# Weighing two heads with one product per value tile

**Trace summary.** The page is one execution under the profiler, slowest core; times in us unless marked ns, Lnnn a source line. Parts: engine busy times, 40 slices in busy tenths (PEclk is TensorE's granted clock), DMA queues, the critical chain, the costliest instruction groups (busy, mean ns, idle before and its releaser), DMA issues.

```text
span 367.3 us, 7062 instructions
## 1 busy us (share of the span) xinstructions
PE 298.0 (81%) x2054; PEld 254.8 (69%) x2056; DVE 237.5 (65%) x869; ACT 226.0 (62%) x617; POOL 187.4 (51%) x192
## 2 busy tenths in 40 slices
PE   8897999899999899999989999999885034566640
PEld 3576988888888788888888898898774023244430
DVE  3667578754568786576878756686736554187890
ACT  3878998788687878868787886878692110210000
POOL 4556677677368656466865645685700206100054
PEclk9999999999999999999999999999999555589975
DMA  7991060632000000000000000000000002400011
GB/s 246 381 338 37 3 114 3 114 60 58 2 0 3 1 2 1 0 0 0 0 0 0 0 2 3 0 4 0 2 1 1 0 0 80 156 2 1 0 43 71
DMA packets 6250, 15.85 MB, mean 43 GB/s; under 512 B 784, under 2 KB 3024, under 8 KB 6224
## 3 DMA queue, kind: packets, MB, share of 16 engines
q0 software_dynamic: 2192, 7.15, 8.4%
q1 hardware_dynamic: 3184, 7.36, 5.6%
q10 hardware_dynamic: 848, 1.03, 0.9%
HBM read 17.60 MB, written 2.13 MB: 54 GB/s over the span
## 4 chain that ended last, share of the span: by engine, by line
PE 41%; DVE 21%; ACT 16%; issue 12%; DMA 4%; POOL 3%; DVEq 2%; SPq 0%; ACTq 0%
PE banks L974 8%; PE banks L1009 7%; PE banks L991 5%; ACT pp L429 4%; PE banks L1020 3%; PE banks L980 3%; PE banks L1010 3%; ACT qs L385 3%; PE banks L989 3%; ACT oT_hi L378 2%; DVE pp L509 2%; DMA experts<-in_wq_dram 2%; PE banks L1000 2%; POOL scratch_rows L355 2%; PE banks L967 2%
## 5 line engine op out<-in xcount | busy, mean ns | idle before, releaser
L278 POOL TENSOR_TENSOR qs<-qs,tab_sb 128x512 f32<-128x512 f32 (+1 forms) x48 | 53.8, 1120 | 42.3 <-ACT qs L385 42.3
L1009 PE MATMUL banks<-pp,values 128*128 128x256 f32 x128 | 40.7, 400 | 7.9 <-ACT pp L429 6.4
L281 POOL TENSOR_TENSOR qs<-qs 128x512 f32<-128x512 f32 x32 | 41.6, 1300 | 9.4 <-DVE qs L509 5.2
L384 ACT ACTIVATE qs<-banks 64x512 f32<-64x512 f32 (+1 forms) x48 | 25.1, 523 | 29.9 <-PE banks L974 26.0
L991 PE MATMUL banks<-kt,qs 128*128 128x264 f32 x128 | 42.5, 414 | 0.0
L329 POOL TENSOR_TENSOR experts<-experts,tern_h 128x512 f16<-128x512 f16 (+1 forms) x32 | 39.9, 1248 | 1.8 <-DVE tern_h L620 1.8
L1020 PE MATMUL banks<-w_hi,oT_hi 128*128 128x256 f32 x128 | 38.3, 299 | 1.9 <-DVE oT_lo L509 1.9
L1020 PE MATMUL banks<-w_lo,oT_hi 128*128 128x256 f32 x128 | 35.6, 278 | 0.0
L1020 PE MATMUL banks<-w_hi,oT_lo 128*128 128x256 f32 x128 | 35.5, 277 | 0.0
L509 DVE TENSOR_TENSOR oT_lo<-banks,oT_hi 128x512 fp32r<-128x512 f32 x32 | 22.1, 691 | 16.0 <-ACT oT_hi L378 16.0
L451 ACT ACTIVATE pp<-pp,small 128x256 f32<-128x256 f32 x64 | 32.2, 503 | 0.0
(11 more groups left out here) (173 smaller groups left out, 901.3 us busy)
## 6 DMA issues: line engine op xcount, KB each, us to landing
experts<-in_masks_dram POOLq DMA_DIRECT2D x8, 512.0 KB, 6.7
experts<-in_wq_dram SPq DMA_DIRECT2D x4, 512.0 KB, 12.9
experts<-in_wo_dram SPq DMA_DIRECT2D x2, 512.0 KB, 12.5
spill<-in_wo_dram SPq DMA_DIRECT2D x2, 512.0 KB, 13.2
rows<-in_x_dram SPq DMA_DIRECT2D x1, 768.0 KB, 13.5
xscore<-scratch_rows SPq DMA_DIRECT2D x2, 264.0 KB, 3.6
xscore<-scratch_rows ACTq DMA_DIRECT2D x2, 264.0 KB, 3.9
experts<-in_wk_dram SPq DMA_DIRECT2D x1, 512.0 KB, 4.6
```

The source lines that it names most:

```text
L278: nc.gpsimd.tensor_tensor(sw, sw, (sin_sb if width == 1 else sinq_sb)[:, :].unsqueeze(1).to_broadcast([P, width, S]), ALU.mult).then_inc(s ...
L281: nc.gpsimd.tensor_tensor(dst, dst, sw, ALU.add).then_inc(rotation_done, 1)
L1009: mm(ot[:, h * S:(h + 1) * S], values[:, 0, g * D:(g + 1) * D], pT[:, h, 0:S], start=True, stop=False)
```

**Old kernel.**

| what | before |
|---|---|
| median of 3 runs | 368.66 us (368.62 to 368.94) |
| profiled execution, its own time | 369.12 us |
| its span | 367.3 us |
| TensorE busy, products | 298.0 us, 81% of the span, x2054 |
| TensorE busy, weight loads | 254.8 us, 69% of the span, x2056 |
| VectorE / ScalarE / GpSimd busy | 237.5 / 226.0 / 187.4 us |
| TensorE busy from 40 to 160 us and from 160 to 280 us | 115.16 and 112.11 of 120 us |
| granted TensorE clock in the same stretches | 1.00 and 1.00 |
| L1009, keys 0 to 127, 256 columns, x128 | 40.7 us |
| L1010, keys 128 to 255, 128 columns, x128 | 24.6 us |

**Task.**

```python
probs = jax.nn.softmax(scores, axis=-1)          # b, 16 heads, 256, 256; causal and chunk mask
o = jnp.einsum('bhst,bthd->bshd', probs, v)      # the weighing: v is shared by 4 heads of a group
return o.reshape(B, S, N_HEADS * HEAD_DIM) @ wo
```

**Patch.** Each of the two products takes both heads: its moving operand runs over the two heads' rows of `pT` (384 numbers apart, 256 or 128 of them taken), and its result goes to both halves of the bank. The same numbers are multiplied; the first product of 512 columns now writes the whole bank before the second, of 256 columns, adds to the upper half of each head.

```diff
@@ -1005,9 +1005,9 @@
                 pe.wait_ge(probsT_ready, v + 1)
                 need(pe, oT_hi_ready, v)
                 need(pe, oT_lo_ready, v)
-                for h in range(2):
-                    mm(ot[:, h * S:(h + 1) * S], values[:, 0, g * D:(g + 1) * D], pT[:, h, 0:S], start=True, stop=False)
-                    i = mm(ot[:, h * S + P:(h + 1) * S], values[:, 1, g * D:(g + 1) * D], pT[:, h, S:384], start=False, stop=True)
+                heads = ot.rearrange("p (h s) -> p h s", h=2)
+                mm(heads, values[:, 0, g * D:(g + 1) * D], pT[:, :, 0:S], start=True, stop=False)
+                i = mm(heads[:, :, P:S], values[:, 1, g * D:(g + 1) * D], pT[:, :, S:384], start=False, stop=True)
                 i.then_inc(product_in_bank, 1)
```

**Estimate beforehand.** TensorE was taken as the engine the chain of waits mostly runs through; with block starts unmoved, only block length counted, about 0.01 us less per step, 0.3 us in all, giving 368.3 us, between 367.3 and 368.9.

**After the run.** The kernel now needs 1.2% more time.

The changed kernel takes 372.60 us (median of 5, 371.53 to 374.98) against 368.66 us (median of 5, 368.15 to 369.27), a ratio of 1.0115 with a 95% interval of 1.0077 to 1.0154: slower. The profiled execution took 372.6 us, with a span of 370.8 us against 367.3 us.

A forecast was written before the change was run, and what follows sets the result against it.

The forecast's parts named there:

- The block of products: Weighing products on TensorE's chain in each of 32 steps: 0.86 + 0.43 + 0.27, or 1.56 us, against 1.57 us before.
- Weight loads were hidden: In the weighing, eight weight loads per step become four, but no time for them shows on the chain.
- nothing fixed per pass: Weighing time goes with the columns; single-pass products bound a fixed part at 8 ns per merge, 1.0 us in all.
- about 0.01 us per step: Gain expected from the fp32 passes of the weighing over 32 steps, 0.3 us in all.
- TensorE sits idle for ScalarE's copy: Wait before each weighing's first product, 16.1 us over 32 steps; the copy covers both heads, so the start doesn't move.
- The way named for a slower kernel: Weighing's 512-column passes hopping between heads' rows stream a tenth slower: 0.13 us per block, 4 us, 372.7 us; slower had 0.09.

**Why the prediction was wrong.**

The main cause: at one place in the first batch, VectorE and GpSimd collide, in instructions that the change doesn't touch. VectorE's second normalization of the next batch's rows takes 2.50 us in place of 0.40 us, because it gets through only after two DMA issues and a product of GpSimd have run to their end. TensorE waits for it, so that its transposes start 2.05 us later, and then works at a lower clock (0.54 on average for 3.7 us), which costs another 1.62 us. Together that is the 3.7 us by which the weighing behind this place starts later; 0.20 us of it is won back by the end of the attention, and the spans differ by 3.5 us. With that overlap taken out by moving one GpSimd product, the kernel with both heads in one product takes 367.79 us in place of 372.60 us.

Point by point:

- The block of products takes 1.56 us in place of 1.57 us. Right: 1.12 + 0.43 = 1.55 us. Weight loads were hidden, nothing fixed per pass showed, and rows of two heads stream at the same rate as those of one.
- That is about 0.01 us per step, 0.3 us in all. Right in size, where nothing else happens. With the overlap taken out of both kernels, the time from the second weighing to the last one is 232.66 us merged (44.04 to 276.70) and 232.97 us separate (44.32 to 277.29), 0.31 us less; the medians are 367.79 and 368.07 us. That is one trace of each (the separate one of an execution of 369.55 us, longer than its median mostly behind the attention), and the intervals of the two medians against the kernel before overlap, so a gain is likely but not proven.
- TensorE sits idle for ScalarE's copy, 16.1 us together, and the start of the block doesn't move. The number adds two queues of TensorE, 6.4 us in front of products and 9.7 us in front of weight loads. The conclusion holds: 6.4 us became 6.6 us.
- So the kernel takes 368.3 us. Wrong, and this is the step that failed: the sum held the weighing block alone and put everything behind it at nothing, as if VectorE's and GpSimd's work would follow unchanged. What stood there in its place was 2.10 us more for the two normalizations (3.60 in place of 1.50 us) and 1.62 us for the clock behind the longer idle time, against the 0.3 us that the block could give.
- The way named for a slower kernel, two heads' rows streaming a tenth more slowly for 372.7 us, met the measured 372.60 us almost exactly, by luck: it is wrong as a cause, since the block took 1.55 us and no tenth more. With both heads merged in the 25 later weighings only, the kernel took 368.83 us, ratio 0.9998 (0.9986 to 1.0010); with the seven first only, 373.90 us.

What made the stall come about is known in part. The merged form alone doesn't do it: with all 32 weighings merged and a small repeated product that makes that of step 3 end later, the kernel took 368.44 us without a stall. With only the weighing of step 3 merged, one and the same program took 371.4 to 373.1 us in three of ten executions and at most 369.1 us in the others. The change does bring VectorE to its split of a weight tile earlier (0.66 us ahead of GpSimd's expert product in place of 0.58 us), and in the traces the stall stands at 0.64 us and more and is absent at 0.61 us and less. But this lead is gone before the collision: the split waits for GpSimd and ends 1.08 us after the end of GpSimd's rotation with or without the stall, and the second normalization starts 0.12 us after GpSimd's mask issue in all of these traces. So the lead goes along with the stall and is not shown to cause it. No run made the kernel with separate products stall, and why GpSimd wins in one case and VectorE in the other is open.

The trace before had the warning in it. The normalization ran twice at 64 us, and took 1.24 us once and 0.40 us the other time; the long one ended 0.15 us after the end of a GpSimd product, and GpSimd went straight on to its next work. VectorE's split in front took 1.71 us in place of 1.21 us and GpSimd's product 2.14 us in place of 1.16 us. TensorE stood idle 1.64 us for all this. Such a stretch, on the path and with both engines waiting for each other, is where a small shift can change more than itself.

The clock term could be read only in part ahead. TensorE idled 1.64 us there before and kept its clock of 1.00 (2.4 GHz); it idled 3.81 us after, and 0.50 (1.2 GHz) followed for some microseconds. With the seven first weighings merged the same stall came with about twice as long at the low level, 6.8 against 3.4 us, part of it while TensorE was still idle. So once the stall comes, its price is not one number, and the executions of the changed kernel spread from 371.53 to 374.98 us.

**What to carry to other kernels.**

When a change gains a few hundredths of a microsecond per step, look for the places where the same instruction has very different durations in the trace before, above all VectorE operations from SBUF to SBUF beside GpSimd work without gaps: here a stall of 2.1 us at such a place cost more than ten times the 0.3 us that the change can bring. If such an instruction is on TensorE's path, arrange for GpSimd to be free there before judging any other change; here a move of one GpSimd product turned a loss of 1.15% into a gain of 0.34%, part of which the move gives to the kernel with separate products as well. When two engines wait for each other, compare their distance at the place of the collision, not where one of them set out: a lead seen before it can be gone there. And a time that agrees with a named rival doesn't prove the rival's mechanism: doing the change in one part of the run at a time showed that it was in one place.

**What the runs showed of the hardware that was not expected.**

- A VectorE normalization waited 2.1 us over three GpSimd instructions in a row, two DMA issues (1.17 us) and a product (1.30 us), and finished 0.16 us behind the last. It didn't get its turn between them. The same happened in all three traces with the stall (2.50 us each).
- The order in which the two engines' records start didn't decide who waited: in eight traces the normalization starts 0.12 us after the mask issue, and it takes 2.50 us in three and 0.40 us in five.
- Waiting goes both ways in a row: at this place VectorE's split took 1.53 to 1.78 us, always ending 1.08 us behind GpSimd's rotation, and GpSimd's expert product behind it took 2.10 to 2.14 us in place of 1.16 us.
- Where the normalization gets through, GpSimd's first mask issue takes 643 to 648 ns (five traces), and 616 ns in the three with the stall. VectorE's getting through costs GpSimd 0.03 us; the reverse costs VectorE 2.1 us.
- One merged product among 32 was enough to make the kernel take either some 368.5 or some 372 us from one execution to the next; its median, 368.61 us, hides this, and only the list of times shows it.
